# Folded attention weights in four pieces, used from the first edge tile on, and one weight residual moved behind the edge stage

### Which function is being tuned?

```python
xn  = layernorm(x)                                       # 256 x 512
adj = zeros(256, 256).at[src, dst].add(1.0)              # 4352 edges, and a weighted one for layer 1
gnn = adj @ (xn @ W.T + b) / adj.sum(-1, keepdims=True)
q, k, v = split(xn @ W_qkv)                              # 8 heads of 64
q1, k1 = elu(q @ R) + 1, elu(k @ R) + 1                  # R is 64 x 32, the same for all heads
z   = q1 @ (k1.T @ v) / (q1 @ k1.sum(0) + 1e-6)          # per head
x1  = x + gnn + z @ W_out + b_out
```

### What was edited?

The block of query weights, and that of key weights, is stored in four pieces of 128 x 512, each with all the rows of R's product for one m, and each piece is a DMA of its own. The order of the loads is: edge weights, the small table with R, pieces 0 and 1 of the queries, x, pieces 2 and 3, then the four of the keys. The folds stand at edge tiles 0, 1, 4, 5, 7, 8, 9, 10 instead of 4 to 11; statistics, normalization and transposes of x come one tile later. The residual of `OUT0` leaves tile 31: one half stands behind the last tile, the other behind z's normalization. The residual of three bias rows moves from tile 31 to behind that of `kv`. Some semaphores are shared to make room for those of the pieces.

```diff
-FOLD_AT, TURN_AT, QUERY_AT, KEY_AT, VALUE_AT = 4, 5, 12, 14, 16
+TURN_AT, QUERY_AT, KEY_AT, VALUE_AT = 6, 12, 14, 16
+FOLD_AT = (0, 1, 4, 5, 7, 8, 9, 10)
...
             sp.dma_start(edge_i[:, 2, :], edges[:, 2, :]).then_inc(sem("ew_in"), 16)
+            sp.dma_start(smr[:, :], small).then_inc(sem("small_in"), 16)
+
+            def load_piece(n, m):
+                a = slice(m * D, (m + 1) * D)
+                sp.dma_start(raw[:, n, a], stream[n, :, a]).then_inc(sem(f"piece{n}{m}_in"), 16)
+
+            load_piece(0, 0)
+            load_piece(0, 1)
             for tt in range(NT):
                 sp.dma_start(xs[:, tt, :], x[tt * P:(tt + 1) * P, :]).then_inc(sem(f"x{tt}_in"), 16)
+            load_piece(0, 2)
+            load_piece(0, 3)
...
-            sp.dma_start(smr[:, :], small).then_inc(sem("small_in"), 16)
-            load(0)
+            for m in range(KT):
+                load_piece(1, m)
             sp.dma_start(bgs[:, :], bg[0, :].partition_broadcast(P)).then_inc(sem("bg_in"), 16)
-            load(1)
...
             def fold(n, m):
 
                 pe.wait_ge(sem("small_in"), 16)
-                pe.wait_ge(sem(f"raw_in{n}"), 16)
+                pe.wait_ge(sem(f"piece{n}{m}_in"), 16)
                 for kt in range(KT):
-                    a = slice(kt * D + m * P, kt * D + (m + 1) * P)
+                    a = slice(m * D + kt * P, m * D + (kt + 1) * P)
...
-                if FOLD_AT <= j < FOLD_AT + 2 * KT:
-                    fold((j - FOLD_AT) // KT, (j - FOLD_AT) % KT)
+                if j in FOLD_AT:
+                    fold(FOLD_AT.index(j) // KT, FOLD_AT.index(j) % KT)
...
+            def low_half(i, h):
+
+                a = slice(h * 1024, (h + 1) * 1024)
+                dve.wait_ge(sem("hi_cut"), i + 1)
+                ins = dve.tensor_tensor(w_lo[i % SLOTS][:, a], raw[:, raw_index(i) % RAWS, a],
+                                        f32(w_hi[i % SLOTS][:, a]), ALU.subtract)
+                if h:
+                    ins.then_inc(sem("raw_used"), 1)
...
-                if j in (3, 4):
-                    stats("ln0", x_tiles[j - 3], j - 3, f"x{j - 3}_in", 16)
-                if j in (5, 6):
-                    normalize("ln0", x_tiles[j - 5], j - 5, xn_tiles[j - 5])
+                if j in (4, 5):
+                    stats("ln0", x_tiles[j - 4], j - 4, f"x{j - 4}_in", 16)
+                if j in (6, 7):
+                    normalize("ln0", x_tiles[j - 6], j - 6, xn_tiles[j - 6])
...
-                if j in (14, 22, 31):
-                    low_block((14, 22, 31).index(j))
+                if j in (14, 22):
+                    low_block((14, 22).index(j))
...
-                if j == 31:
-                    low("rows", wide_lo[0:UNIT_ROW + 1, 1024:1024 + D], rows[0:UNIT_ROW + 1, ROW_V1, :],
-                        wide_hi[0:UNIT_ROW + 1, 1024:1024 + D])
                 if j == 32:
                     low("pr_a", pr_lo[:, 0:D], bank[6][:, :], pr_hi[:, 0:D])
+            low_half(OUT0, 0)
             dve.wait_ge(sem("kv_done"), nth("kv_done", 1))
...
             low("kv", wide_lo[:, 0:2 * ZW], fb[:, 0:2 * ZW], wide_hi[:, 0:2 * ZW])
+            low("rows", wide_lo[0:UNIT_ROW + 1, 1024:1024 + D], rows[0:UNIT_ROW + 1, ROW_V1, :],
+                wide_hi[0:UNIT_ROW + 1, 1024:1024 + D])
             low("pr_b", pr_lo[:, D:2 * D], bank[7][:, :], pr_hi[:, D:2 * D])
...
             dve.reciprocal(degr[:, :], deg[:, :]).then_inc(sem("degr"), 1)
+            low_half(OUT0, 1)
             for tt in range(NT):
                 low_turned("z", v_lo, v_hi, tt)
...
+    for n in range(UNSPLIT):
+        packed[n] = packed[n].reshape(P, KT, KT, P).transpose(0, 2, 1, 3).reshape(P, -1)
```

More of the change, by code:

```diff
@@ L89, with raw_count @@
 RAW_STATIC = UNSPLIT + STATIC_AT
+def raw_count(r):
+    return 16 * (r // RAWS + (0 if r % RAWS < UNSPLIT else 1))
 N_RAW = UNSPLIT + BLOCKS + 1
@@ L111 @@
 NORMS = (("ln0", 2), ("z", 2), ("ln1", 2), ("h0", 2), ("ln2", 2), ("ln4", 2), ("ln5", 2))
+B2 = (("b2_0", 1), ("b2_1", 1))
+SHARES = (("shares0", 2), ("shares1", 1))
+SECOND = (("k1", 2), ("q1", 2))
 LN = (("ln0", 2), ("ln1", 2), ("ln2", 2), ("ln3", 2), ("ln5", 2))
-CUTS = (("ln0", 2), ("fold", 4), ("q", 1), ("k", 1), ("v", 2), ("rows", 1), ("pr_a", 1), ("adj", 2), ("kv", 1), ("pr_b", 1),
+CUTS = (("ln0", 2), ("fold", 4), ("q", 1), ("k", 1), ("v", 2), ("pr_a", 1), ("adj", 2), ("kv", 1), ("pr_b", 1),
         ("z", 2), ("ln1", 2), ("h0", 2),
@@ L117 @@
 SERIES = {
+    "b2_hi": B2, "b2_lo": B2, "shares_hi": SHARES, "shares_lo": SHARES, "fs": SECOND,
     "bn": LN, "mv": LN, "var": LN, "rstd": LN, "xn": NORMS,
@@ L125 @@
 }
+SHARED_NAMES = {"b2_0": "b2_", "b2_1": "b2_", "shares0": "shares_", "shares1": "shares_"}
 def series(name):
     stage, _, what = name.rpartition("_")
+    what = SHARED_NAMES.get(stage, "") + what
     before = 0
@@ L622, in last_down @@
                 weights_ready(pe, i)
-                pe.wait_ge(sem("b2_1_lo"), 1)
-                pe.wait_ge(sem("shares1_lo"), 1)
+                pe.wait_ge(sem("b2_1_lo"), nth("b2_1_lo", 1))
+                pe.wait_ge(sem("shares1_lo"), nth("shares1_lo", 1))
                 pe.wait_ge(sem("shared_row"), 1)
@@ L706, in _ @@
             pe.wait_ge(sem("cols_in"), 16)
-            pe.wait_ge(sem(f"raw_in{RAW_STATIC % RAWS}"), nth(f"raw_in{RAW_STATIC % RAWS}", 16 * (RAW_STATIC // RAWS + 1)))
+            pe.wait_ge(sem(f"raw_in{RAW_STATIC % RAWS}"), raw_count(RAW_STATIC))
             for kt in range(KT):
@@ L756, in _ @@
             pe.wait_ge(sem("q1_f"), nth("q1_f", 2))
-            pe.wait_ge(sem("q1_fs"), 2)
+            pe.wait_ge(sem("q1_fs"), nth("q1_fs", 2))
             for tt in range(NT):
@@ L873, in high_block @@
                 r = raw_index(i)
-                act.wait_ge(sem(f"raw_in{r % RAWS}"), at(nth(f"raw_in{r % RAWS}", 16 * (r // RAWS + 1)), lap, 16))
+                act.wait_ge(sem(f"raw_in{r % RAWS}"), at(raw_count(r), lap, 16))
                 if i >= SLOTS:
```

### What does the profiler show before the change?

One profiled execution on the slowest core, in us unless ns is written; L12 is line 12 of the kernel. 1 busy time (PEld: TensorE's weight loads), 2 busy tenths in 40 slices (PEclk: granted clock), 3 DMA queues, 4 the chain that ended last, 5 costly groups with the idle time before them and its releaser, 6 DMA issues.

```text
span 272.4 us, 4350 instructions
## 1 busy us (share of the span) xinstructions
PE 265.2 (97%) x1613; PEld 230.3 (85%) x1613; DVE 209.3 (77%) x394; ACT 133.9 (49%) x198; POOL 17.5 (6%) x30
## 2 busy tenths in 40 slices
PE   7899999999999999999999999999999999999995
PEld 6799988887777789997869989899898998989883
DVE  7999899777788598867778989886866768684174
ACT  4597757256443166586137734554445544452011
POOL 4100000000100109000030000000000000000010
PEclk9999999999999999999999999999999999999999
DMA  6895440400434139414402248775444640000002
GB/s 192 329 348 202 202 156 0 156 0 0 155 152 150 47 117 350 137 55 154 154 0 69 89 164 315 295 278 182 159 165 162 257 153 32 0 0 0 0 0 77
DMA packets 6798, 37.13 MB, mean 136 GB/s; under 512 B 1493, under 2 KB 1749, under 8 KB 2560
## 3 DMA queue, kind: packets, MB, share of 16 engines
q1 hardware_dynamic: 6640, 36.91, 37.2%
q10 hardware_dynamic: 144, 0.03, 0.1%
HBM read 36.42 MB, written 0.52 MB: 136 GB/s over the span
## 4 chain that ended last, share of the span: by engine, by line
PE 91%; DMA 3%; DVE 3%; issue 1%; SPq 1%; ACT 0%; POOL 0%; DVEq 0%; POOLq 0%
PE bank L386 21%; PE bank L387 21%; PE bank L388 21%; PE bank L454 5%; PE bank L393 4%; PE bank L404 4%; DMA raw<-stream 3%; PE bank L395 3%; PE bank L453 3%; PE bank L466 3%; PE bank L429 2%; PE bank L421 1%; DVE bnst L1071 1%; PE bank L649 1%; PE bank L847 1%
## 5 line engine op out<-in xcount | busy, mean ns | idle before, releaser
L1096 DVE TENSOR_TENSOR w_lo<-raw,w_hi 128x2048 fp32r<-128x2048 f32 x30 | 68.4, 2287 | 14.9 <-ACT w_hi L878 14.9
L878 ACT ACTIVATE w_hi<-raw 128x2048 fp32r<-128x2048 f32 x30 | 57.2, 1910 | 21.0 <-PE bank L388 21.0
L386 PE MATMUL bank<-xT_hi,w_hi 128*128 128x256 f32 x192 | 55.2, 287 | 0.1
L387 PE MATMUL bank<-xT_lo,w_hi 128*128 128x256 f32 x192 | 54.2, 282 | 0.0
L388 PE MATMUL bank<-xT_hi,w_lo 128*128 128x256 f32 x192 | 54.2, 282 | 0.0
L386 PEld LDWEIGHTS bank<-xT_hi,w_hi 128*128 128x128 f32 x192 | 36.7, 191 | 1.2 <-issue 0.6
L387 PEld LDWEIGHTS bank<-xT_lo,w_hi 128*128 128x128 f32 x192 | 36.7, 191 | 0.3
L388 PEld LDWEIGHTS bank<-xT_hi,w_lo 128*128 128x128 f32 x192 | 36.7, 191 | 0.0
L973 ACT ACTIVATE fa<-bank,colsb 128x256 f32<-128x256 f32 x40 | 16.8, 471 | 31.9 <-PE bank L388 31.9
L386 PE MATMUL bank<-w_hi,wide_hi 128*128 128x512 f32 x80 | 31.8, 397 | 0.0
L388 PE MATMUL bank<-w_hi,wide_lo 128*128 128x512 f32 x80 | 31.6, 395 | 0.0
(11 more groups left out here) (318 smaller groups left out, 552.4 us busy)
## 6 DMA issues: line engine op xcount, KB each, us to landing
raw<-stream SPq DMA_DIRECT2D x33, 1024.0 KB, 4.9
xs<-x SPq DMA_DIRECT2D x2, 256.0 KB, 2.9
rows<-rows SPq DMA_DIRECT2D x1, 512.0 KB, 9.6
rows<-rows SPq DMA_DIRECT2D x1, 256.0 KB, 5.2
out<-xs SPq DMA_DIRECT2D x1, 256.0 KB, 2.1
out<-xs SPq DMA_DIRECT2D x2, 128.0 KB, 1.8
b2s<-b SPq DMA_DIRECT2D x1, 128.0 KB, 7.5
wf2s<-wf SPq DMA_DIRECT2D x1, 128.0 KB
```

The costliest lines, as they stand in the source:

```text
L386: pe.matmul(o, a_hi, b_hi, start=first, stop=False)
L387: pe.matmul(o, a_hi, b_lo, start=False, stop=False)
L878: act.activation(w_hi[i % SLOTS][:, :], raw[:, r % RAWS, :], ACT.Copy).then_inc(sem("hi_cut"), 1)
L1096: dve.tensor_tensor(w_lo[i % SLOTS][:, :], raw[:, raw_index(i) % RAWS, :], f32(w_hi[i % SLOTS][:, :]), ALU.subtract).then_inc(sem("raw_use ...
```

### How fast was the old version?

| | |
|---|---|
| median of 3 runs | 274.05 us (273.93 to 274.16) |
| the profiled execution | 274.19 us, span 272.4 us |
| TensorE busy (PE) | 265.2 us, 97% |
| VectorE busy (DVE) | 209.3 us, 77% |
| ScalarE busy (ACT) | 133.9 us, 49% |
| share of PE in the chain that ended last | 91% |
| share of DMA in it | 3% |

### What was expected?

TensorE bounds the kernel, busy 265.2 of 272.4 us; removing its stall at the first fold gives about 1.0 us, the second half nothing, a sum of minus 1.0. Forecast 273.1 us, 8 times in 10 between 272.7 and 273.7.

### Faster or slower?

New time over old: 0.9963, so close to no change.

The changed kernel takes 273.03 us (median of 12 runs, 272.45 to 273.62), the kernel before 273.98 us beside it (12 runs, 273.64 to 275.87). The ratio is 0.9963 (95% interval 0.9949 to 0.9976), about 1 us less. The profiled execution took 272.53 us with a span of 270.7. The two profiled executions lie 1.7 us apart, more than the medians, since the one of before took longer than its kernel's median and the one of after less.

The account below looks back on a forecast made before the run.

Parts of the forecast that it names:

- that stall of about 1.0 us: At the fifth edge tile TensorE idles 0.85 us before the first fold, for the 1 MB weight block; worth about 1.0 us.
- The first two pieces land at 5 to 6 us: Early edge stage: 256 KB pieces issued at about 1.7 and 2.1 us land before TensorE's folds at about 6.9 and 8.5.
- The second half: Moving VectorE's residual of 2.29 us out of the edge stage gives nothing by itself.
- no edge tile waited for it: Edge stage: no edge tile waited for VectorE's residual of 2.29 us, so moving it gains nothing.
- The halves fit into idle times: VectorE: halves of some 1.15 us fit idle times of 1.73 and 1.17, the 0.68 row residual one of 0.83.
- z's residual is not pushed so far that TensorE notices: Behind the tight second half: if z's residual is pushed, TensorE still has some microseconds before reading it.
- The way to no gain: Pieces in 2 KB rows land late; TensorE stalls at first and third folds by over 1 us together: 274.3 us.

### Why was the prediction right in its time and incomplete in its cause?

**The main cause.** Before the change TensorE met two limits at the same place of the edge stage, one under the other. In two traces of the kernel before TensorE was through the first five edge tiles (0 to 4) at 9.8 and 9.6 us. Then the first fold needed a 1 MB weight block, which stopped it until 10.83 us in one trace and not at all in another. Behind that fold, edge tile 5 needed one-hot rows that were ready only at about 10.9 us, since VectorE did the statistics of x at tiles 3 and 4. Whichever came later set the start of tile 5: 11.71 us in the first trace of the kernel before, 11.07 in the second. Taking away one alone gives little: with only the pieces the kernel took 273.65 us (273.81 before, beside it), with only the statistics one tile later 273.50 (273.76 before). With both, and folds and residuals at their old places, it took 272.70 us with pieces (273.68 before) and 272.89 with the whole block ahead of x (273.81 before). The change relieves both, the block by early pieces, the rows by folds placed ahead of tile 5 and by later statistics, and takes 273.03 us where the kernel before takes 273.98. The block alone moved ahead of x, with the statistics at their old tiles, was not tried; that the rows then stop TensorE is read from the kernel with only the pieces.

For the kernels whose folds stand at tiles 4 to 11 the start of tile 5 fixes the rest. The last column is the third minus the second, in us, from each trace:

| kernel | tile 5 starts | product for z starts | difference |
|---|---|---|---|
| before, first trace | 11.71 | 57.28 | 45.57 |
| before, second trace | 11.07 | 56.65 | 45.58 |
| only the residuals moved | 11.20 | 56.77 | 45.57 |
| only the pieces | 11.07 | 56.65 | 45.58 |
| only the statistics later | 10.39 | 55.99 | 45.60 |
| block whole ahead of x, statistics later | 10.41 | 56.01 | 45.60 |
| pieces ahead of x, statistics later | 10.20 | 55.82 | 45.62 |

The difference moves by 0.05 us while the start of tile 5 moves by 1.5: what these kernels differ in behind tile 5 costs or gives TensorE nothing on the way to z. From the product for z to the end it is 215.1 to 215.3 us in all traces, the changed kernel's too.

The bold lines below are the steps of the prediction.

**TensorE waits for something else only once, at the first fold for the weight block, and that stall of about 1.0 us is the gain.** The size came out right, the cause only half. The prediction read one wait in one trace and took what lies behind it to be free. The missing term is the next wait: rows of tile 5, ready at 10.93 (10.44 plus 0.49) in that same trace, while without the stall TensorE would have come to it at 10.7 (11.71 less 1.0). Rows ready then let tile 5 start at 11.07 in the second trace, so the block's stall alone was worth about 0.6 us in the first, not 1.0. That execution took 274.19 us; in the second, of 273.60 us, there was no stall at the block, only the waits for rows. With pieces alone that wait of 0.48 us showed itself and the gain was under 0.2 us: none of its 11 runs took over 273.72 us, while 16 of the 29 runs of the kernel before beside it took 273.8 or more. That fits a block that comes late in a part of the runs only. The prediction left the later statistics out of its sum, and did not see that the two folds put ahead, 1.6 us of TensorE's work, relieve the rows too. Either of them is enough: the whole change with the statistics at their old tiles took 272.81 us, and without the early folds the later statistics did it (272.70 and 272.89 us). So the time came out because the change also takes away the wait for the rows, for which the prediction had no term; that part is luck.

**The first two pieces land at 5 to 6 us, and TensorE needs them at 6.9 and 8.5.** It held by luck. The first two pieces took 4.3 and 4.6 us to land, not 2.9, and were there at 6.0 and 6.7 us; the first fold came at 6.38, half a microsecond sooner than forecast, so 0.4 us were left. Pieces 2 and 3 landed at 8.7 and 9.3 us, ahead of their folds at 10.96 and 12.55. In two other traces of kernels with early folds the first piece took 4.8 us and the first fold waited 0.17 and 0.23 us for it.

**The second half, the moved residuals, gives nothing by itself.** Alone it took 273.57 us, 0.2 us under the kernel before, and its trace shows no part of that behind the start of tile 5, where all of the moved work stands; so alone it held. But in the change it is needed: with the residuals back at tile 31 the kernel took 273.74 us (273.81 before), and TensorE waited 0.66 us for the rows of tile 32. The failed step is "no edge tile waited for it": that was so with VectorE's old timing, and with TensorE's old delay. The early folds put x's transposes later, VectorE stood 0.84 us at x's residual and carried that to tile 32, whose rows were ready only at 51.72 us; TensorE came to them at 51.0, where it had come at 52.39 in the first trace of the kernel before. With the folds at their old tiles and the residuals at tile 31 the rows were ready at 50.71, TensorE came at 50.91 without a wait, and the kernel took 272.70 us. So the early folds make the debt that the moved residuals pay; neither is needed if the block is issued ahead of x and the statistics come a tile later.

**The halves fit into idle times, and z's residual is not pushed so far that TensorE notices.** It held: VectorE's idle times of 1.73, 0.83 and 1.17 us shrank to 0.55, 0.23 and none, and the time from z's product to the end stayed at 215.1 us.

**The way to no gain, late pieces in 2 KB rows,** did not happen in the time: with the folds at their old tiles, two 256 KB pieces ahead of x (272.70 us) and the whole 1 MB block ahead of x (272.89 us) gave the same within the spread of their runs. But the pieces did land late. Issued at the same 1.66 us, the first piece of the change landed at 6.0 us, and the whole block, four times as much, at 6.7. The Trainium skill's page "DMA: Bandwidth & Descriptors", section "Measured (HBM→SBUF, 128 partitions, SWDGE, issued from GpSimd)", advises transfers of 1 MiB or more for at least 75% of the peak rate; these loads are issued from SyncE, and the traces agree as far as this pair goes: between 4 and 5 us the DMA engines moved 125 to 207 GB/s in the four traces with pieces ahead of x, and 426 with the block whole. Whether the size of the transfers or their 2 KB rows does it was not tried.

### What carries over to other kernels?

A stall on the critical engine is worth only what is left when the next thing it needs is also on time: before counting it, look up when the inputs of the following step were ready, in the same trace. Two limits that end close together hide one another, so a fix of one looks all but useless: here one alone gave 0.2 to 0.3 us by the medians, both together 0.9 to 1.0. Moving work earlier on one engine can make those that wait for its other work later; look for the place, here 35 us further on, where the delayed engine had little slack. Cutting a load into pieces to have the first part sooner is worth a look at when the whole would land: here it was 0.7 us later than the first quarter, and early enough for folds at the old tiles.

### What did the runs show of the hardware that was not expected?

TensorE's first edge matmuls differ from run to run. With 256 columns they take 0.41 to 0.42 us at first and 0.28 later; in the first trace of the kernel before the shorter time is reached at 7.36 us, in its second trace at 5.77, although the granted clock stands at full speed (2.4 GHz) for every stretch there. TensorE had been busy since 1.7 us in both, but for 0.2 us of idle ahead of the first edge matmul in the second. The Trainium skill's page "TensorE: Matmul & The Clock Gate", section "What's actually happening", says that the number of slow matmuls at the start varies between runs of one kernel; the traces agree as far as the durations go, and the clock's rows do not show it. Before the change a fast start was lost again in the wait at tile 5; after it nothing takes it back, which fits that the changed kernel's runs spread over 1.2 us and those with only the pieces over 0.2 us. That is argued and not shown, since one run of each is traced.

The same 1 MB block of the same kernel, issued at 2.60 us in both traces, landed 8.1 us later in one and 6.8 in the other; the first fold started at 10.83 and at 9.59 us, the second time without a wait for it. In the kernels with only the residuals moved and with only the statistics later, where a 4 KB load behind the block changed its place, it was 7.6 and 6.8 us. Why was not tried.

The first 256 KB piece of that block, issued at 1.66 us ahead of x as the whole block was in another kernel, needed nearly as long: 4.3 us in two traces and 4.8 in two more, against 5.0 for the 1 MB. Issued at 2.60 us behind x, a first piece took 5.0 us, and the whole block 6.8 to 8.1.
